# First-pass attention scores by 64-query blocks of two heads, with maxima over 64-column pieces

**Profile.** How to read it: one execution, slowest core, us unless ns; L and a number is a source line. 1 busy time by engine, 2 the same in 40 slices (tenths; PEclk the granted TensorE clock), 3 DMA queues, 4 the chain that set the end, 5 groups by cost and what they waited for, 6 DMA issues and landing times.

```text
span 652.9 us, 14844 instructions
## 1 busy us (share of the span) xinstructions
PE 625.6 (96%) x5678; PEld 522.3 (80%) x5678; DVE 530.0 (81%) x1055; ACT 423.8 (65%) x798; POOL 332.5 (51%) x528
## 2 busy tenths in 40 slices
PE   8987899999999879999999999999999999999995
PEld 6854566666666548888899999999999999888884
DVE  5799999999998734579878988888888888458886
ACT  2537788899988874542267877787877787432232
POOL 3227677878767661100365454545554530078854
PEclk9999999999999999999999999999999999999999
DMA  3864435655630000000387776778776774032311
GB/s 100 172 136 88 90 83 92 117 119 138 114 81 20 12 17 10 17 2 1 121 272 247 261 258 225 264 232 277 250 257 232 245 233 145 19 96 83 98 49 64
DMA packets 79670, 87.11 MB, mean 133 GB/s; under 512 B 54225, under 2 KB 69073, under 8 KB 79601
## 3 DMA queue, kind: packets, MB, share of 16 engines
q0 software_dynamic: 11872, 54.53, 25.4%
q1 hardware_dynamic: 67312, 31.12, 19.8%
q10 hardware_dynamic: 416, 0.52, 0.3%
HBM read 63.87 MB, written 9.31 MB: 112 GB/s over the span
## 4 chain that ended last, share of the span: by engine, by line
PE 75%; DVE 11%; ACT 4%; issue 3%; SPq 3%; DMA 2%; POOL 2%; POOLq 0%; DVEq 0%; ACTq 0%
PE PS L554 71%; DVE NM L1078 3%; DVE NM L1074 2%; PE PS L565 2%; ACT PF L927 2%; SPq L1598 1%; PE PS L765 1%; DMA X<-in_x 1%; DMA QT<-NMT 1%; SPq L1604 1%; POOL PF L1496 1%; PE PS L713 1%; DVE RR L1039 1%; DVE RA L1032 1%; ACT WH L874 0%
## 5 line engine op out<-in xcount | busy, mean ns | idle before, releaser
L1283 DVE TENSOR_TENSOR HF<-SS,PS 128x256 f32<-128x256 f32 (+2 forms) x141 | 68.7, 487 | 67.2 <-ACT SS L973 38.0
L1362 DVE TENSOR_TENSOR WL<-RAW,WH 128x768 fp32r<-128x768 f32 x125 | 118.3, 958 | 4.2 <-ACT WH L874 3.9
L973 ACT ACTIVATE SS<-PS 128x256 f32<-128x256 f32 (+2 forms) x141 | 62.0, 439 | 79.9 <-PE PS L554 78.1
L874 ACT ACTIVATE HH<-HF 128x256 fp32r<-128x256 f32 (+1 forms) x120 | 58.1, 484 | 72.0 <-DVE HF L1283 69.5
L554 PE MATMUL PS<-WH,HH 128*128 128x256 f32 x355 | 103.3, 291 | 0.2
L874 ACT ACTIVATE WH<-RAW 128x768 fp32r<-128x768 f32 x125 | 103.4, 841 | 0.0
L1496 POOL TENSOR_SCALAR_AFFINE_SELECT PF<-PF 128x512 f32<-128x512 f32 x128 | 83.3, 674 | 38.7 <-ACT PF L927 38.4
L554 PE MATMUL PS<-WH,HL 128*128 128x256 f32 x355 | 100.4, 283 | 0.0
L554 PE MATMUL PS<-WL,HH 128*128 128x256 f32 x355 | 100.4, 283 | 0.0
L927 ACT ACTIVATE PF<-PS 128x1536 f32<-128x1536 f32 x64 | 92.7, 1449 | 9.5 <-PE PS L554 8.6
L554 PE MATMUL PS<-XGL,WH 128*128 128x256 f32 x320 | 90.5, 283 | 0.0
(11 more groups left out here) (212 smaller groups left out, 1525.4 us busy)
## 6 DMA issues: line engine op xcount, KB each, us to landing
ys<-YO SPq DMA_DIRECT2D x16, 256.0 KB, 3.1
RAW<-in_wsh SPq DMA_DIRECT2D x4, 768.0 KB, 4.6
XT<-in_xt SPq DMA_DIRECT2D x8, 256.0 KB, 3.3
X<-in_x SPq DMA_DIRECT2D x8, 256.0 KB, 3.5
xn<-YY SPq DMA_DIRECT2D x16, 128.0 KB, 1.7
out<-X SPq DMA_DIRECT2D x15, 128.0 KB, 1.7
ys<-YO SPq DMA_DIRECT2D x7, 128.0 KB, 2.1
RAW<-in_wsh SPq DMA_DIRECT2D x2, 384.0 KB, 5.3
```

Source lines behind the costliest of these rows:

```text
L874: return eng.activation(o, i, ACT.Copy)
L973: eng.activation(ss, both(i, bank(b))[0], ACT.Silu).then_inc(free[b] if dense(i) else silu, 1)
L1283: eng.tensor_tensor(hf, ss, both(c, bank(b))[1], ALU.mult).then_inc(free[b], 1)
L1362: eng.tensor_tensor(WL[q % 2][:, c], RAW[raw_of(q)][:, c], WH[q % 2][:, c].bitcast(F32), ALU.subtract).then_inc(w_lo, 1)
```

**Timings so far.**

| what | value |
| --- | --- |
| time, median of 3 (lowest to highest) | 655.23 us (654.88 to 656.13) |
| the profiled execution's own time | 654.9 us |
| its span in the trace | 652.9 us |
| PE busy, matmuls | 625.6 us (96%), 5678 |
| PE weight loads | 522.3 us (80%) |
| DVE busy | 530.0 us (81%) |
| ACT busy | 423.8 us (65%) |
| POOL busy | 332.5 us (51%) |
| granted TensorE clock, mean | 0.998 |

**Computes.**

```python
def attn(x, Wq, Wk, Wv, Wo, b_out):            # x: 8 x 256 x 256, 32 heads of 8, 8 kv heads
    q = rope((x @ Wq) as 8 x 32 x 256 x 8)
    k = rope((x @ Wk) as 8 x 8 x 256 x 8)
    v = (x @ Wv) as 8 x 8 x 256 x 8
    scores = einsum('bkgtd,bksd->bkgts', q as 8 x 8 x 4 x 256 x 8, k) / sqrt(8)
    scores = where(causal, scores, -inf)
    ctx = softmax(scores) @ v
    return ctx @ Wo + b_out
def ffn(x, w_router, wg, wu, wd, sg, su, sd):  # 8 experts of 640, 2 for a token, 2 shared ones
    scores = sigmoid(x @ w_router.T); w, i = top_k(scores, 2); w = w / sum(w)
    routed = sum over the two experts of w * (silu(x @ wg.T) * (x @ wu.T)) @ wd.T
    shared = sum over j of (silu(x @ sg[j].T) * (x @ su[j].T)) @ sd[j].T
    return routed + shared
x = x + layernorm(attn(layernorm(x), ...))
x = x + layernorm(ffn(layernorm(x), ...))
```

**Change tried.** For the first pass QT is laid out in four blocks of 64 queries, each with its heads side by side, so that a weight load of 128 columns holds 64 queries of two neighbouring heads. Each block is multiplied only by its own keys: 64, 128, 192 and 256 of them, where before queries 0 to 127 met 128 keys and queries 128 to 255 met 256. The triangle mask is added by one matmul where there were two. The maxima are taken over pieces of 64 columns (6 in the early part, 14 in the late one) and joined by a new reduction, `whole`, once for four steps. The transpose of Q by DMA is issued in two halves of 64 tokens, the turned maxima are 24 rows of 512 instead of 48 of 256, and the turn ("t" in ORDER) stands earlier in a step.

```diff
@@ -56,7 +56,7 @@
           -68, "q": -60, "k": -59, "k_first": -77, "k_third": -71, "f_fourth": -67, "k_twice": -66}
 BACK = {"b_turn": 46, "b_turned": 45, "b_out": 53, "b_taken": 54, "b_dev": 55, "b_add": 57, "b_stats2": 61, "b_dev2": 63,
         "b_norm2": 66, "b_turn2": 70, "b_high": 69, "b_low": 68, "b_route": 75, "b_kept": 73}
-ORDER = "x a 2 b d l s1 s0 m0 s2 w m1 v t V m2 m3 s3 T W"
+ORDER = "x a 2 b t d l s1 s0 m0 s2 w m1 v V m2 m3 s3 T W"
 
 
 PICKS = ((0, 14), (14, 2))
@@ -383,21 +383,22 @@
         RB = ab("RB", [P, 2, 320], F32)
         RR = ab("RR", [P, 2, 320], F32)
         RT = ab("RT", [P, 2, 320], F32)
-        QT = ab("QT", [P, 3, 16, 256], BF16)
+        QT = ab("QT", [P, 3, 4, 16, 64], BF16)
         KT = ab("KT", [P, 3, NG, 256], BF16)
         VZ = ab("VZ", [P, 4, 2, 4, 96], F32)
         YC = ab("YC", [P, 2, 256], F32)
         RC = ab("RC", [P, 2, 8], F32)
-        NMT = ab("NMT", [48, 2, 256], BF16)
-        NM = ab("NM", [P, 2, 2, 16], F32)
-        NR = ab("NR", [P, 2, 16], F32)
-        NBF = ab("NBF", [P, 2, 48], BF16)
+        NMT = ab("NMT", [24, 2, 512], BF16)
+        NM = ab("NM", [P, 2, 16, 2, 4], F32)
+        NF = ab("NF", [P, 4, 2, 4], F32)
+        NR = ab("NR", [P, 4, 2, 4], F32)
+        NBF = ab("NBF", [P, 4, 24], BF16)
         PF = ab("PF", [P, 3, 1536], F32)
         CB = ab("CB", [P, 326], BF16)
         WQX = ab("WQX", [P, 2, 2, 384], F32R)
         XTX = ab("XTX", [P, 2, 2, 2, 128], F32R)
         ident = CB[:, 0:128]
-        other = CB[:, 128:256]
+        twice = CB[:, 128:256]
         upper = CB[:, 256:320]
         att.close()
 
@@ -529,7 +530,7 @@
 
         def turned_in(e, i):
 
-            e.wait_ge(d_q[i % 2], 16 * (i // 2 + 1))
+            e.wait_ge(d_q[i % 2], 32 * (i // 2 + 1))
             e.wait_ge(d_k[i % 2], 16 * (i // 2 + 1))
 
         def read(e, key):
@@ -569,30 +570,30 @@
 
                 return KT[64 * a:64 * a + 64, n // 8 % 3, n % 8, lo:hi]
 
+            def pair(n, a, lo, hi):
+
+                g = n % 8
+                return QT[64 * a:64 * a + 64, n // 8 % 3, lo:hi, 2 * g:2 * g + 2, :]
+
             def heads(n, a, lo, hi):
 
-                g = n % 8
-                return QT[64 * a:64 * a + 64, n // 8 % 3, 2 * g:2 * g + 2, lo:hi]
-
-            def tops(k, c, a):
-
-                for j in range(2):
-                    at = 256 * j + 128 * a
-                    t = mm(bank(c, at, at + 128), heads(k, a, 0, 128)[:, j, :], side(k, a, 0, 128), False)
-                return t
-
-            def corners(o, a, m):
+                return pair(n, a, lo, hi).rearrange("p i j t -> p j i t")
+
+            def above(b, at, step, a):
 
                 own = slice(64 * a, 64 * a + 64)
-                lo = 64 * (a ^ m)
-                mm(o[:, :, lo:lo + 64], (ident, other)[m][own, :], upper[own, :].unsqueeze(1).broadcast_to([64, 2, 64]), m == 0, False)
+                o = PS[:, 512 * b + at:512 * b + at + 2 * step].rearrange("p (i t) -> p i t", i=2)[:, :, 0:64]
+                mm(o, twice[own, :], upper[own, :].unsqueeze(1).broadcast_to([64, 2, 64]), True, False)
+
+            def block(k, a, i, o):
+
+                return mm(o, pair(k, a, i, i + 1).rearrange("p i j t -> p (i j t)"), side(k, a, 0, 64 * i + 64), False)
 
             def cornered(k, c, a):
 
-                o = bank(c).rearrange("p (j a t) -> p a j t", a=2, j=2)[:, a, :, :]
-                corners(o, a, 0)
-                corners(o, a, 1)
-                return tops(k, c, a)
+                above(c, 192 * a, 128, a)
+                block(k, a, 0, bank(c, 192 * a, 192 * a + 64))
+                return block(k, a, 1, bank(c, 192 * a + 64, 192 * a + 192))
 
             def early(k):
 
...
@@ -630,14 +631,12 @@
                 e.wait_ge(free[c], f0)
                 e.wait_ge(free[c + 1], f1)
                 e.wait_ge(n_m, m)
-                for m in range(2):
-                    for a in range(2):
-                        corners(bank(cs[a]).rearrange("p (j t) -> p j t", j=2)[:, :, 128:256], a, m)
-                for j in range(2):
-                    for a in range(2):
-                        t = mm(bank(cs[a], 256 * j, 256 * j + 256), heads(k, a, 128, 256)[:, j, :], side(k, a, 0, 256), False)
-                        if j:
-                            t.then_inc(laid, 1)
+                for a in range(2):
+                    above(cs[a], 128, 256, a)
+                for a in range(2):
+                    block(k, a, 2, bank(cs[a], 0, 192))
+                for a in range(2):
+                    block(k, a, 3, bank(cs[a], 192, 448)).then_inc(laid, 1)
 
             def weigh(n):
                 b, g = n // 8, n % 8
@@ -806,9 +805,9 @@
                 elif what == "turn":
                     e.wait_ge(n_3, i + 1)
                     c = take(s)
-                    o = bank(c, 0, 128).bitcast(BF16)
-                    for T in range(2):
-                        t = eng.transpose(o[0:48, 128 * T:128 * T + 128], NBF[:, T, :], ident)
+                    o = bank(c, 0, 256).bitcast(BF16)
+                    for k in range(4):
+                        t = eng.transpose(o[0:24, 128 * k:128 * k + 128], NBF[:, k, :], ident)
                     t.then_inc(full[c], 1)
                 elif what == "pass2":
                     pass2(i)
...
@@ -1066,17 +1065,28 @@
             def maxima(k, part):
 
                 h, q = k // 4 % 2, k % 4
-                o = NM[:, h, part, 4 * q:4 * q + 4]
-                e.wait_ge(n_1, k // 4 - 1)
+                o = NM[:, h, :, :, q].rearrange("p v a -> p a v")
+                e.wait_ge(zero, 2)
+                e.wait_ge(n_w, k // 4 - 1)
                 if part == 0:
                     c = use["early", k][0]
                     made(e, ("early", k))
-                    eng.tensor_reduce(o, bank(c).rearrange("p (h t) -> p h t", t=128), AXX, ALU.max, negate=True).then_inc(free[c], 1)
+                    eng.tensor_reduce(o[:, :, 3:8:2], bank(c, 0, 384).rearrange("p (a v t) -> p a v t", a=2, v=3), AXX, ALU.max,
+                                      negate=True).then_inc(free[c], 1)
                 else:
                     c = lates[k][0]
                     e.wait_ge(laid, 2 * k + 2)
-                    eng.tensor_reduce(o.rearrange("p (j a) -> p a j", a=2), bank(c, 0, 1024).rearrange("p (a j t) -> p a j t", a=2, j=2),
+                    eng.tensor_reduce(o[:, :, 9:16], bank(c, 0, 1024).rearrange("p (a v t) -> p a v t", a=2, v=8)[:, :, 0:7, :],
                                       AXX, ALU.max, negate=True).then_inc(n_m, 1)
+
+            def whole(m):
+
+                e.wait_ge(n_m, 4 * m + 4)
+                for k in range(4):
+                    read(e, ("early", 4 * m + k))
+                e.wait_ge(n_1, m)
+                eng.tensor_reduce(NF[:, :, :, :].rearrange("p z a q -> p z (a q)"),
+                                  NM[:, m % 2, :, :, :].rearrange("p (z r) a q -> p z (a q) r", r=4), AXX, ALU.min).then_inc(n_w, 1)
 
             def divide(k):
                 b, a = k // 4, k % 4
...
@@ -1335,6 +1345,8 @@
                     maxima(i, 0)
                 elif what == "lates":
                     maxima(i, 1)
+                elif what == "neg" and s[2] == 0:
+                    whole(i)
                 elif what == "divide":
                     divide(i)
                 elif what == "b_add":
...
@@ -1439,13 +1452,11 @@
                 eng.tensor_tensor(RS[:, i:i + 1], VE[:, i:i + 1], mhalf[:, :], ALU.pow).then_inc(rs, 1)
 
             def neg(m, part):
-                src = NM[:, m % 2, :, :].rearrange("p t (i a) -> p t a i", a=2)
-                nb = NBF[:, :, :].rearrange("p t (a s i) -> p t a s i", a=2, s=3)
-                nr = NR[:, :, :].rearrange("p t (a i) -> p t a i", a=2)
+                src = NF[:, :, :, :]
+                nb = NBF[:, :, :].rearrange("p q (a s z) -> p z a s q", a=2, s=3)
+                nr = NR[:, :, :, :]
                 if part == 0:
-                    for k in range(4):
-                        read(e, ("early", 4 * m + k))
-                    e.wait_ge(n_m, 4 * m + 4)
+                    e.wait_ge(n_w, m + 1)
                     made(e, ("turn", m - 1))
                     eng.tensor_copy(nb[:, :, :, 0, :], src).then_inc(n_0, 1)
                 elif part == 1:
@@ -1595,8 +1606,9 @@
                     b, T = i // 2, i % 2
                     e.wait_ge(q_4, i + 1)
                     e.wait_ge(scored, 16 * (b - 2))
-                    eng.dma_start_transpose(QT[:, b % 3, :, 128 * T:128 * T + 128],
-                                            QC[:, T, :, :].rearrange("p h d -> p (h d)")).then_inc(d_q[T], 16)
+                    for k in range(2):
+                        eng.dma_start_transpose(QT[:, b % 3, 2 * T + k, :, :],
+                                                QC[64 * k:64 * k + 64, T, :, :].rearrange("p h d -> p (h d)")).then_inc(d_q[T], 16)
                 elif what == "k":
```

(29 more changed lines are left out.)

**Outcome.** Change in run time: +2.9%.

The changed kernel took 674.28 us (median of 8, 672.61 to 675.68) against 655.3 us (median of 8) before: ratio 1.0291, 95% interval 1.0274 to 1.0308, so 2.9% or 19 us slower.

What follows compares the result with a forecast made beforehand. VectorE was taken to set the pace from about 60 to 205 us, ScalarE next. Net 0.20 us a step over 45 steps gave 9 us at most; less a third, about 6 us: 649 us, 8 in 10 between 643 and 656.5.

Steps and rivals of the forecast that it cites:

- a longer path of the maxima: The path of the maxima gets one link longer; one of two reasons for taking a third off the gain.
- strongest way to the other side: SyncE's queue: 16 more Q transposes of 1.9 us delay the maxima's DMA; 659 us with nothing else gained; no separate chance.
- all ways to a slower kernel together: The chance that the changed kernel is slower, by whatever way: 0.19, against 0.73 faster and 0.08 within 0.2%.
- The gain that was forecast: In the attention steps: at most 9 us from 45 steps of 0.20 us, less a third, about 6 us.
- as the sum said: On VectorE: 128 fewer columns in early and late maxima at 1.04 ns each, saving 0.27 us a step.
- the join: On VectorE: the new reduction reads 128 columns once in four steps, estimated at 0.28 us, or 0.07 us a step.
- the forecast saw little to gain: Steps at the start, waiting for the projections, and after the last maxima were said to gain little.

Runs made afterwards that it cites:

- the first attempt: Transposes of Q and K one step later: changed kernel with the turn put back 679.36 us, kernel before with the halves 674.86 us, kernel before itself 666.75 us.

**Why the prediction was wrong.**

The forecast was 649 us, a gain of 6 us; the measured time was 674.3 us, 19 us above the kernel before. The main cause is that the change puts two things in the way of the maxima, neither of which is the arithmetic that it removes: TensorE meets the turn of the maxima too early (10 us), and the transposes of Q, split in two, hold up the DMA of the maxima (15 us when they are alone).

**The early turn, 10 us.** The change to the order list moved TensorE's turn of the maxima from behind the weighing by the values to right behind the late scores. TensorE then reached it before GpSimd had made the last of the parts of the maxima, and took nothing else meanwhile: 19.3 us idle in 14 of 16 turns, against 1.3 us before. With the turn alone put back the changed kernel took 663.9 us instead of 674.3, and the kernel before with the turn alone moved took 664.9 us instead of 654.9. The forecast named a longer path of the maxima, by the new join, but put this line of the diff at nothing and gave no reason. That is the step that failed first, and the diff and the trace of before held what it needed: the turn waits for the last of four GpSimd operations, and in the kernel before that one was done only 1.2 to 2.2 us ahead of it in the twelve turns from 63 to 201 us, while the diff moved the turn ahead of the weighing and of the front and back work that filled this time.

**The halves of the transpose, 15 us alone.** The forecast had this as its strongest way to the other side: a half might hold SyncE's queue as long as a whole and delay the DMA of the maxima behind it. The mechanism was right and its size far off. A half held the queue 1.77 us at the median, a whole 1.95 us, and the way from the first transpose to the issue of the maxima grew by 1.5 us at the mean in twelve groups, from 4.5 to 6.0 us. The kernel before with the halves alone took 670.0 us, 15.1 us more, 3.2 us of it before the first attention step in the trace. The forecast put the case at 659 us, 4 us above the kernel before. That does not follow from its own words: a microsecond or two in each of 16 batches is 16 to 32 us. The delay of a batch was well judged and the sum over the batches was not made. And it gave all ways to a slower kernel together a chance of only 0.19, though in the trace of before the transposes of K, half as large as those of Q (by columns, not by partitions), held the queue 1.75 us, so there was a sign that the hold does not shrink with the size.

The Trainium skill says in "DMA: Bandwidth & Descriptors", section "Rules for kernel authors", that two transfers to disjoint partition halves serialize, because both use the same DMA engines, and that one transfer of 128 partitions should be used. The traces agree that splitting brought nothing here: the two halves stand one behind the other in the queue and hold it 3.4 us together at the mean, where one whole held it 2.25.

**The place in the queue, not the issues as such.** With the transposes moved behind the DMA of the maxima and the loads of x kept ahead, the halves cost 1.6 us (659.8 against 658.1 us for the same moves with whole transposes), and between the first and the last attention step no cost is seen (197.3 against 197.4 us). That order costs 2.7 us within the steps by itself, so up to about as much could be hidden in it; it is far from the 9.3 us that the halves cost there in the old order. Being ahead in the queue is also being ahead in the DMA engines; the runs do not part the two.

**The clock went with it.** In the changed kernel the granted clock of TensorE fell from 1.00 to 0.50 (2.4 to 1.2 GHz) in or right behind idle stretches, 23.9 us in the attention, where in the kernel before it never fell there. At half the clock 23.9 us hold at most what 12 us would, so up to 12 of the lost microseconds may run through it, as an estimate. It is taken here as a consequence of the two waits, which is argued and not shown. The turn alone gave 6.8 us of low clock, all of it right behind waits at the turn (1.49 and 2.89 us). The halves alone gave 10.2 us, of which 3.4 stand behind a wait of 2.15 us for the DMA of the maxima, and 6.8 behind 0.90 us of idle time in which TensorE waited for ScalarE. The Trainium skill, "TensorE: Matmul & The Clock Gate", section "Part 1: The HAM clock gate (the "warmup" mystery)", says that the clock depends on how busy TensorE has been of late and has two states; the trace agrees, with 0.50 and 1.00 and nothing else in its clock records.

**The gain that was forecast.** The work of VectorE shrank as the sum said. The early maxima took 544 ns instead of 682 and the late ones 1080 instead of 1213, which is 0.27 us a step; the join took 358 ns in four steps, 0.09 us a step, where 0.07 was forecast. VectorE was busy 11.1 us less in all. As time, all of the change but the place of the turn and the halves was worth 6.1 us where the queue delayed both kernels alike (670.0 us with the halves alone, 663.9 us with the whole change except the place of the turn). That it equals the forecast is in part luck: the forecast worked it out for a kernel in which VectorE sets the pace, and here it was measured in one that also waits for the DMA of the maxima, and 1.7 of the 4.9 us between the two traces lie before the first attention step, where the forecast saw little to gain. In the order with the transposes moved it was worth about 1 us, within the uncertainty: TensorE and VectorE were busy 7.1 and 5.6 us less in 140 us and the steps took as long. So VectorE being busy 96% of the time did not make it the only limit, and the 6 us are not a gain that is there under any order. What holds the steps in that case stays open; its trace has waits for the transposes themselves.

**The sum.** 655 us, plus 15 for the halves, less 6 for the rest of the change, plus 10 for the turn, gives 674 us, as measured. Only the last term tests the sum: the 6 us are the difference between two runs of this same chain, while the turn was measured on the kernel before (10.0 us) and fits the changed one (10.3 us).

**What to carry to other kernels.**

Price every line of a diff that only moves work or splits a transfer, before the lines that shrink work: here the arithmetic was worth 6 us at best, and a moved letter in an order list and a loop of two around a DMA cost 25. For each moved instruction on an engine that works in order, ask when its last input is ready and what stands behind it; for a transpose by DMA that is split take the hold of each part as that of the whole unless a row shows otherwise, multiply the delay by the number of times that it occurs, and look at what small, urgent transfer is issued behind it. When a transfer is moved out of the way, look at everything that was issued behind it: the first attempt here only exchanged the wait for the maxima for a wait for the next input.

**What the runs showed of the hardware.**

- A transpose by DMA of 64 x 2048 bf16 elements within SBUF held the issuing queue 1.77 us (median of 32, 1.25 to 2.55), one of 128 x 2048 held it 1.95 us (median of 16, 1.75 to 3.11). One of 128 x 1024 held it 1.75 us (median of 16, 1.24 to 2.18). The time from issue to landing was 4.5 us at the median for the first two.
- GpSimd's cast of 128x32 values from f32 to bf16 took 207 ns before and 325 ns after, with the same number of elements. What changed is the order in which they lie: in the destination a step of 24 elements innermost instead of neighbours, in the source neighbours instead of a step of 2. The last subtraction went from 244 to 340 ns:

```profile
L1450 POOL CAST NBF<-NM x16: 203/207/392, 35.9 to 221.9; 128x32 bf16<-128x32 f32 x16
...
L1459 POOL TENSOR_TENSOR NBF<-NR,NBF x16: 243/244/245, 36.8 to 223.6; 128x32 bf16<-128x32 f32 x16
```

```profile
L1461 POOL CAST NBF<-NF x16: 314/325/332, 37.8 to 238.4; 128x32 bf16<-128x32 f32 x16
...
L1470 POOL TENSOR_TENSOR NBF<-NR,NBF x16: 333/340/343, 39.0 to 240.2; 128x32 bf16<-128x32 f32 x16
```

These four operations lie on the path that the turn waits for, some 0.35 us longer in all (1.26 instead of 0.91 us). That the layout is the reason was not tried apart.
